# A gated attention block with a quantized feed-forward on one Trainium2 core: the first head's products on another engine, weights unpacked in other gaps, and the last down products spread

## The chip, the core and the metric

The kernel runs on one core of a Trainium2 chip. A core has five engines that work at the same time, each through its own list in order: TensorE (PE, matmuls and transposes into PSUM), VectorE (DVE), ScalarE (ACT), GpSimd (POOL) and SyncE (SP, which issues most DMAs). They wait for one another by semaphores. The metric is device time in microseconds of one execution. Three runs of the kernel before took 936.42, 938.06 and 938.78 us; the median is 938.06.

## The reference

The block has 16 sequences of 256 channels and 512 positions, and two steps with a gate each:

```python
x = x + tanh(g_xattn) * xattn(ctx, ctx, layernorm(x), taps, D, 8)
x = x + tanh(g_ffn) * ffn(layernorm(x), gate_up_packed, gate_up_scales, down_packed, down_scales)
```

`xattn`: for each of 32 heads of 8 channels the products of all pairs of context channels (`k_i * v_j`, both the context) are convolved along the positions with that head's taps, a skip term is added, the result is weighed with the normed input (`q_i`) and summed over `i`. `ffn`: weights of four bits with scales for groups of 128 are unpacked; gate and up (512 to 2 x 1408), `silu(gate) * up`, down (1408 to 512), then a division by the root mean square of the row.

## The kernel before

A head is 128 rows (16 sequences x 8 channels) of 512 positions. Its attention is a causal convolution, done on TensorE with Toeplitz blocks of the taps (`conv`, four output blocks n = 0 to 3, where block n sums n + 1 input blocks). Since the context stands on both sides, products (i, j) and (j, i) are the same and 288 columns hold them all. To keep precision the products exist as a high and a low 16-bit half: `pairs` multiplies (`pair32`), ScalarE rounds (`pairs_high`), `pairs_low` subtracts. In the kernel before, `pairs` and `pairs_low` of all heads are GpSimd's, two calls a head (columns of blocks 0, 1 and of blocks 2, 3). VectorE weighs each output block (`weigh`, three instructions that read the convolution in PSUM), and the terms are summed, for heads 0 to 3 by TensorE (`gather`), later by VectorE (`sum_terms`).

Four heads make a group of 512 rows, and eight groups go through the feed-forward: 22 tiles of gate and up, each in four steps of two matmuls, with a rescale by ScalarE between the steps (`rescale`, L711), since the scales change every 128 inputs. Gate tiles end in `silu` on ScalarE, up tiles in `make_h` on VectorE; `h_high` (ScalarE) and `h_low` (GpSimd) split the product into halves. One h chunk is 128 of the 1408 inner channels, so there are 11, and `down` multiplies each chunk of each head with the down weights in three matmuls. When all 11 chunks of a head are summed in PSUM, `square_y` (ScalarE), `y_scalars` (three small GpSimd instructions), `finish` (VectorE) and `store` (SyncE, two DMAs) complete the head.

The order has two parts. Heads 0 to 3 and the unpacking of weights (`gate_bits` and `gate_values`, `down_bits` and `down_values`, six and three batches, all on VectorE) are written out by hand, engine by engine. From head 4 on a table of ticks decides: `place(tick, stage, ...)`, 88 ticks a group, one step of gate and up in almost every tick, and every engine walks the ticks and takes what is its own. Group g's feed-forward lies beside the attention of the heads of later groups; in the last group's 88 ticks no attention is left. Down products of a group's heads lie in the ticks of the next group; those of the last group, heads 28 to 31, have no next group and follow behind all gate and up tiles. `y_home` says in which PSUM bank a head's sum is kept: `y_sum`, and for heads 29 to 31 the banks of gate and up, free by then.

## Time and profile before

| what | value |
| --- | --- |
| median of three runs | 938.06 us |
| the profiled execution | 938.59 us |
| its span, first to last instruction | 936.8 us |
| TensorE busy | 863.2 us, 92% |
| GpSimd, VectorE, ScalarE busy | 641.6, 623.1, 592.4 us |
| DMA, mean over the span | 68 GB/s |

A row in order of time has the start in us from the span's start, the duration in us, engine, line, operation, what is written and read, the shape and how many instructions stand together; in brackets how long the engine had been idle and what ended that. TensorE's matmuls overlap: a row's duration is longer than the distance of two starts. Line numbers are those of the kernel before.

### The profile page before, as it was taken

To read this page: it belongs to the slowest core of one execution; us is meant where nothing else is said; L and a number is where in the kernel's file an instruction comes from. 1 tells how busy PE (TensorE), PEld (TensorE's weight loads), DVE (VectorE), ACT (ScalarE), POOL (GpSimd) and SP (SyncE) were. 2 spreads that over 40 slices of the span, in tenths; PEclk is the share of its full clock that TensorE was granted. 3 is DMA by queue.
4 is the path that set the end of the run, shared out by engine and by line. 5 is a ranking of instruction groups with operands and counts; after the bars stand their busy time and mean duration, and the time that the engine had idled before them with its cause. 6 is when DMAs were issued, how large, how long until landed. Compare 5 with 4: busy or idle time off the path is not lost.

```text
span 936.8 us, 14160 instructions
## 1 busy us (share of the span) xinstructions
PE 863.2 (92%) x4994; PEld 497.9 (53%) x4994; DVE 623.1 (67%) x1246; ACT 592.4 (63%) x964; POOL 641.6 (68%) x645
## 2 busy tenths in 40 slices
PE   2999677779999999999999999999999999999997
PEld 1889444445555555555555555555555555543443
DVE  6789889877666767677766767777677766511110
ACT  3335366766777776666776776767666766677740
POOL 6766544588888788878887888878887877212121
PEclk9999898999999999999999999999999999999999
DMA  5115010344434333433334442323443320000001
GB/s 160 65 44 113 27 35 14 78 81 81 92 72 84 79 68 81 86 90 88 92 90 92 92 84 69 86 62 78 92 90 87 90 70 12 12 12 13 21 15 42
DMA packets 80117, 64.14 MB, mean 68 GB/s; under 512 B 51312, under 2 KB 61168, under 8 KB 79920
## 3 DMA queue, kind: packets, MB, share of 16 engines
q1 hardware_dynamic: 79040, 61.06, 28.4%
q10 hardware_dynamic: 1008, 2.20, 0.7%
q8 instruction: 39, 0.64, 0.5%
q14 instruction: 30, 0.25, 0.1%
HBM read 54.71 MB, written 8.53 MB: 68 GB/s over the span
## 4 chain that ended last, share of the span: by engine, by line
PE 74%; DVE 11%; ACT 8%; issue 4%; POOL 2%; DMA 1%; SPq 0%; ACTq 0%; POOLq 0%; DVEq 0%
PE conv L536 19%; PE gate_up L557 13%; PE gate_up L559 12%; PE y_sum L587 7%; PE y_sum L586 7%; PE y_sum L585 7%; ACT gate_up L711 3%; ACT pair_hi L679 2%; PE y_sum L513 2%; PE turn_a L482 2%; DVE o_cols L986 2%; DVE z L967 2%; PE turn_b L482 1%; PE gate_up L536 1%; DVE z L970 1%
## 5 line engine op out<-in xcount | busy, mean ns | idle before, releaser
L711 ACT ACTIVATE gate_up<-gate_up,step_scale 128x512 f32<-128x512 f32 x528 | 342.6, 662 | 179.2 <-PE gate_up L559 176.5
L557 PE MATMUL gate_up<-xn_cols,w_gu 128*128 128x512 f16 x704 | 269.4, 383 | 17.5 <-ACT gate_up L711 13.6
L559 PE MATMUL gate_up<-xn_cols,w_gu 128*128 128x512 f16 x704 | 268.5, 381 | 0.0
L536 PE MATMUL conv<-pair_hi,t_in 128*128 128x288 f16 x1184 | 243.9, 290 | 24.5 <-DVE z L975 16.7
L536 PEld LDWEIGHTS conv<-pair_hi,t_in 128*128 128x128 f16 x1184 | 116.1, 99 | 109.3 <-DVE z L975 23.1
L986 DVE TENSOR_REDUCE o_cols<-z 128x128 f32<-128x1280 f32 x112 | 166.3, 1485 | 3.1 <-issue 0.3
L836 POOL TENSOR_TENSOR pair_lo<-pair,pair_hi 128x1152 f16<-128x1152 f32 x64 | 152.6, 2397 | 11.9 <-ACT pair_hi L679 11.8
L810 POOL TENSOR_TENSOR pair<-c_cols 128x1024 f32<-128x1024 f32 x64 | 144.7, 2260 | 18.2 <-ACT c_cols L663 15.1
L1019 DVE SCALAR_TENSOR_TENSOR silu_g<-gate_up,step_scale,silu_g 128x512 f32<-128x512 f32 x88 | 65.8, 747 | 122.8 <-PE gate_up L559 122.8
L967 DVE TENSOR_TENSOR z<-conv,q_cols 128x512 f32<-128x512 f32 x120 | 82.5, 688 | 79.6 <-PE conv L536 79.0
L536 PE MATMUL conv<-pair_lo,t_in 128*128 128x288 f16 x592 | 123.2, 290 | 0.0
L557 PEld LDWEIGHTS gate_up<-xn_cols,w_gu 128*128 128x128 f16 x704 | 69.1, 98 | 99.2 <-ACT gate_up L711 41.0
L559 PEld LDWEIGHTS gate_up<-xn_cols,w_gu 128*128 128x128 f16 x704 | 69.3, 98 | 49.1 <-issue 1.3
L868 POOL TENSOR_TENSOR h_odd<-silu_g,packed_gu 128x512 f16<-128x512 f32 x44 | 51.0, 1159 | 63.7 <-ACT packed_gu L719 63.3
L868 POOL TENSOR_TENSOR h_even<-silu_g,h_even 128x512 f16<-128x512 f32 x44 | 51.0, 1159 | 60.0 <-ACT h_even L719 59.5
L701 ACT ACTIVATE silu_g<-gate_up,step_scale 128x512 f32<-128x512 f32 x88 | 60.7, 690 | 46.9 <-PE gate_up L559 43.4
L679 ACT ACTIVATE pair_hi<-pair 128x1152 f16<-128x1152 f32 x64 | 74.2, 1162 | 2.3 <-POOL pair L812 2.3
L536 PEld LDWEIGHTS conv<-pair_lo,t_in 128*128 128x128 f16 x592 | 58.8, 99 | 15.7
L585 PE MATMUL y_sum<-w_dn,h_even 128*128 128x512 f16 x176 | 66.7, 379 | 0.0
L586 PE MATMUL y_sum<-w_dn,h_even 128*128 128x512 f16 x176 | 66.7, 379 | 0.0
L587 PE MATMUL y_sum<-w_dn,h_even 128*128 128x512 f16 x176 | 66.7, 379 | 0.0
L970 DVE TENSOR_TENSOR z<-conv,q_cols 128x384 f32<-128x384 f32 x120 | 65.8, 549 | 0.0
(145 smaller groups left out, 1232.6 us busy)
## 6 DMA issues: line engine op xcount, KB each, us to landing
c_cols<-ctx_columns SPq DMA_DIRECT2D x24, 384.0 KB, 4.5
q_cols<-x_columns SPq DMA_DIRECT2D x24, 384.0 KB, 5.7
c_in<-ctx SPq DMA_DIRECT2D x64, 128.0 KB
t_in<-toeplitz_taps SPq DMA_DIRECT2D x32, 256.0 KB, 5.9
out<-x SPq DMA_DIRECT2D x64, 128.0 KB
x_in<-x SPq DMA_DIRECT2D x62, 128.0 KB
col_factors<-factor_rows SPq DMA_DIRECT2D x12, 192.0 KB, 5.0
more_factors<-factor_rows SPq DMA_DIRECT2D x12, 192.0 KB, 4.5
```

What stands on the lines that cost most here:

```text
L536: mm = pe.matmul(conv_home(head, n)[:, half, 0:PAIRS], w, m[:, head % 2, 2 * b + half, :], start=(b == 0 and part == 0 and m is pair_hi), ...
L557: pe.matmul(bank, w, xn_cols[:, g % 2, 0, k, :], start=(k == 0), stop=False, skip_group_check=(k > 0))
L559: mm = pe.matmul(bank, w, xn_cols[:, g % 2, 1, k, :], start=False, stop=True, skip_group_check=(k > 0))
L585: pe.matmul(bank, h_at(g, 0, c, rows), w_dn[:, 0, c, :], start=(c == 0), stop=False)
L586: pe.matmul(bank, h_at(g, 0, c, rows), w_dn[:, 1, c, :], start=False, stop=False)
L587: mm = pe.matmul(bank, h_at(g, 1, c, rows), w_dn[:, 0, c, :], start=False, stop=(c == IC - 1))
L711: act.activation(bank, bank, ACT.Copy, scale=step_scale[:, k, up * IC + u:up * IC + u + 1]).then_inc(step_scaled, 1)
L810: pool.tensor_tensor(pair32[:, g, 0:4 * HALF].rearrange("p g (d c) -> p g d c", d=4), spread(first, 0, 4), spread(first, 8, 4), ALU.mult). ...
L836: pool.tensor_tensor(pair_lo[:, head % 2, g, :], pair32[:, g, :], pair_hi[:, head % 2, g, :], ALU.subtract).then_inc(pairs_lo, 1)
L868: pool.tensor_tensor(h_at(g, 1, u, rows), silu_g[:, pair % 2, :], h_at(g, 0, u, rows), ALU.subtract).then_inc(h_lo, 1)
L967: dve.tensor_tensor(spread(first[:, :, 0:HALF], 2 * (HALF + 8), 4), spread(y, HALF, 4), spread(ql, 0, 4), ALU.mult).then_inc(z_filled, 1)
L986: dve.tensor_reduce(o_cols[:, head % 2, n, :].rearrange("p (g c) -> p g c", g=2), z[:, n % 2].rearrange("p g (s c) w -> p g c s w", s=SLOT ...
```

## The change

It has three parts.

The first head's products. `pairs(0, n)` and `pairs_low(0, n)` leave GpSimd's list; VectorE has them as `first_pairs` and `first_low`, the same instructions with the same operands, ahead of and around `stats(1)`. ScalarE takes the first high half before `take_q(0)`, the second behind it, and `scale_rows(1)` behind both.

The unpacking. Calls of `gate_bits`, `gate_values` and `down_bits` move to later places in VectorE's list, mostly from ahead of a weighing to behind it.

The down products of the last two groups. Heads 24 to 27 begin at tick 4 of the last group instead of 8, 21 ticks apart instead of 22, with one chunk every two ticks. Heads 28, 29 and 30 get chunk c at tick 19 + 8c (21, 23), some ticks behind the up step that makes the chunk; head 31 starts at tick 72 when it catches up. Their sums need banks while gate and up still use theirs, so `y_home` gives them the banks of the convolution and of the transposes, which the attention has left; the waits in `down` follow from that.

```diff
-for _n in range(HEADS - QUAD):
+for _n in range(HEADS - 2 * QUAD):
     place_down(GROUP_TICKS * (_n // QUAD + 1) + 8 + HEAD_TICKS * (_n % QUAD), _n, DOWN_CHUNKS, SQUARE_AT, MEAN_AT,
                FINISH_AT)
+LAST_GROUP = GROUP_TICKS * (GROUPS - 1)
 for _i in range(QUAD):
-    place_down(GROUP_TICKS * GROUPS + 8 + IC * _i, HEADS - QUAD + _i, range(IC), IC, IC + 1, IC + 2)
+    place_down(LAST_GROUP + 4 + 21 * _i, HEADS - 2 * QUAD + _i, range(0, 2 * IC, 2), 21, 22, 24)
+for _i in range(QUAD - 1):
+    _first = LAST_GROUP + 19 + 2 * _i
+    place_down(_first, HEADS - QUAD + _i, range(0, 8 * IC, 8), 8 * IC - 7, 8 * IC - 6, 8 * IC - 5)
+place_down(LAST_GROUP + 72, HEADS - 1, [2 * _c if _c < 8 else 17 + 8 * (_c - 8) for _c in range(IC)], 8 * IC - 53,
+           8 * IC - 52, 8 * IC - 51)
...
-            spared = head - (HEADS - QUAD)
-            return sums[:, spared - 1, :] if spared > 0 else y_sum[:, :]
+            return {1: turn_b[:, :], 3: turn_b[:, :], 4: conv_banks[0][:, 0, :], 5: conv_banks[0][:, 1, :],
+                    6: turn_a[:, :]}.get(head - (HEADS - 2 * QUAD), y_sum[:, :])
...
-                    if head <= HEADS - QUAD:
+                    ahead = head - (HEADS - 2 * QUAD)
+                    if ahead <= 0:
                         wait(pe, out_ready, head)
-                    elif head == HEADS - QUAD + 1:
-                        pe.wait_ge(silu_done, GROUPS * IC)
-                        pe.wait_ge(h_ready, GROUPS * IC)
-                if s == 0:
+                    elif ahead == 1:
+                        pe.wait_ge(xn_lo, HEADS)
+                    elif ahead in (2, 3):
+                        pe.wait_ge(out_ready, head - 1)
+                    elif ahead in (4, 5):
+                        pe.wait_ge(z_filled, HEADS * LB * 3)
+                    elif ahead == 6:
+                        pe.wait_ge(x1_ready, HEADS)
+                    else:
+                        pe.wait_ge(out_ready, HEADS - QUAD - 1)
+                if s == 0 or head == HEADS - 1:
                     pe.wait_ge(h_lo, g * IC + c + 1)
...
             make_q(0)
+            pairs_high(0, 0)
             take_q(0)
+            pairs_high(0, 1)
             scale_rows(1)
-            pairs_high(0, 0)
-            pairs_high(0, 1)
...
             q_scalars(0)
-            pairs(0, 0)
-            pairs(0, 1)
-            pairs_low(0, 0)
             q_scalars(1)
-            pairs_low(0, 1)
...
+            def first_pairs(n):
+                if n == 0:
+                    dve.wait_ge(c_cols_ready, 2)
+                g = slice(4 * n, 4 * n + 4)
+                first = c_cols[:, g, 0:HALF]
+                dve.tensor_tensor(pair32[:, g, 0:4 * HALF].rearrange("p g (d c) -> p g d c", d=4),
+                                  spread(first, 0, 4), spread(first, 8, 4), ALU.mult).then_inc(pairs_ready, 1)
+                dve.tensor_tensor(pair32[:, g, 4 * HALF:PAIRS], c_cols[:, g, 0:32], c_cols[:, g, 32:64],
+                                  ALU.mult).then_inc(pairs_ready, 1)
+            def first_low(n):
+                dve.wait_ge(pairs_hi, n + 1)
+                g = slice(4 * n, 4 * n + 4)
+                dve.tensor_tensor(pair_lo[:, 0, g, :], pair32[:, g, :], pair_hi[:, 0, g, :],
+                                  ALU.subtract).then_inc(pairs_lo, 1)
...
+            first_pairs(0)
+            first_pairs(1)
+            first_low(0)
             stats(1)
+            first_low(1)
...
-            gate_bits(0)
-            gate_values(0)
             weigh(0, 0)
...
+            gate_bits(0)
             weigh(0, 2)
...
+            gate_values(0)
             weigh(0, 3)
...
+            weigh(1, 0)
             gate_bits(1)
-            gate_values(1)
-            weigh(1, 0)
...
             split_scales()
+            gate_values(1)
             weigh(1, 3)
...
             weigh(2, 0)
+            weigh(2, 1)
             gate_values(2)
-            weigh(2, 1)
...
             x_low(1)
+            weigh(3, 0)
             gate_values(3)
-            weigh(3, 0)
+            weigh(3, 1)
             down_bits(0)
-            weigh(3, 1)
```

VectorE near the start, before: from the last instruction of `stats(1)` to the first weighing of head 0 (L967).

```order
L953 TENSOR_SCALAR head_small<-head_small 128x1 [waits c_recip]
L1156 TENSOR_REDUCE peaks_at<-gate_scales 128x1 [waits scales_in]
L1158 TENSOR_REDUCE peaks_at<-scales 128x1
L1090 TENSOR_SCALAR packed_gu<-packed_gu 64x512 [waits gu_loaded0]
L1092 TENSOR_SCALAR x<-packed_gu 128x512 [waits bits_done]
L1093 TENSOR_SCALAR x<-packed_gu 128x512
L1096 TENSOR_TENSOR x<-x 128x512 [waits bits_done]
L1106 TENSOR_SCALAR w_gu<-x 128x4x128 [waits bits_done]
L1106 TENSOR_SCALAR w_gu<-x 128x4x128
L1112 TENSOR_SCALAR w_gu<-w_gu 128x4x512 [waits bits_done]
L967 TENSOR_TENSOR z<-conv,q_cols 128x2x4x64 [waits conv_done,q_cols_ready,z_zeroed]
```

VectorE at the same place now, ahead of `stats(1)`: from the last instruction on the taps to the first of `stats(1)`.

```order
L1180 TENSOR_TENSOR h_even<-silu_g,h_even 32x640 [waits k_step]
L973 TENSOR_TENSOR pair<-c_cols 128x4x256 [waits c_cols_ready]
L975 TENSOR_TENSOR pair<-c_cols 128x4x32
L973 TENSOR_TENSOR pair<-c_cols 128x4x256
L975 TENSOR_TENSOR pair<-c_cols 128x4x32
L981 TENSOR_TENSOR pair_lo<-pair,pair_hi 128x1152 [waits pairs_hi]
L948 TENSOR_REDUCE head_small<-c_in 128x1 [waits c_loaded1]
```

The products and the first difference stand in front of `stats(1)`, and the seven unpacking instructions have left this place. Where they went, VectorE now, from `gate_bits(0)` to the fourth weighing of head 0 (L996, L999 and L1004 are a weighing):

```order
L1119 TENSOR_SCALAR packed_gu<-packed_gu 64x512 [waits gu_loaded0]
L1121 TENSOR_SCALAR x<-packed_gu 128x512 [waits bits_done]
L1122 TENSOR_SCALAR x<-packed_gu 128x512
L1125 TENSOR_TENSOR x<-x 128x512 [waits bits_done]
L996 TENSOR_TENSOR z<-conv,q_cols 128x2x4x64 [waits conv_done,o_ready]
L999 TENSOR_TENSOR z<-conv,q_cols 128x2x192
L1004 TENSOR_TENSOR z<-conv,q_cols 128x2x64
L1206 RECIPROCAL gate_zeros<-gate_s 128x66 [waits step_ready]
L1135 TENSOR_SCALAR w_gu<-x 128x4x128 [waits bits_done]
L1135 TENSOR_SCALAR w_gu<-x 128x4x128
L1141 TENSOR_SCALAR w_gu<-w_gu 128x4x512 [waits bits_done]
L996 TENSOR_TENSOR z<-gate_up,q_cols 128x2x4x64 [waits conv_done,o_ready]
```

Four of them stand ahead of the third weighing, three ahead of the fourth. TensorE at the end of the last gate and up, before: the last two steps and the first down products behind them.

```order
L557 MATMUL gate_up<-xn_cols,w_gu 128x512 [waits step_scaled]
L559 MATMUL gate_up<-xn_cols,w_gu 128x512
L557 MATMUL gate_up<-xn_cols,w_gu 128x512 [waits step_scaled]
L559 MATMUL gate_up<-xn_cols,w_gu 128x512
L585 MATMUL y_sum<-w_dn,packed_gu 128x512 [waits h_lo,out_ready]
L586 MATMUL y_sum<-w_dn,packed_gu 128x512
L587 MATMUL y_sum<-w_dn,h_odd 128x512
L585 MATMUL y_sum<-w_dn,packed_gu 128x512 [waits h_lo]
```

TensorE at the same place now, from the last step on (`turn_a`, `y_sum` and `conv` hold the sums of heads 30, 31 and 28):

```order
L565 MATMUL gate_up<-xn_cols,w_gu 128x512 [waits step_scaled]
L567 MATMUL gate_up<-xn_cols,w_gu 128x512
L601 MATMUL turn_a<-w_dn,packed_gu 128x512
L602 MATMUL turn_a<-w_dn,packed_gu 128x512
L603 MATMUL turn_a<-w_dn,h_odd 128x512
L601 MATMUL y_sum<-w_dn,packed_gu 128x512 [waits h_lo]
L602 MATMUL y_sum<-w_dn,packed_gu 128x512
L603 MATMUL y_sum<-w_dn,h_odd 128x512
L601 MATMUL conv<-w_dn,packed_gu 128x512 [waits h_lo]
L602 MATMUL conv<-w_dn,packed_gu 128x512
L603 MATMUL conv<-w_dn,h_odd 128x512
```

Behind the last step stood all 44 chunks; now six stand there, the last four of them for the last chunk of h.

## Rows read from the trace of the kernel before

**Rows 1.** The page's first part: busy us (share), x instructions of each engine.

```profile
PE 863.2 (92%) x4994; PEld 497.9 (53%) x4994; DVE 623.1 (67%) x1246; ACT 592.4 (63%) x964; POOL 641.6 (68%) x645
```

**Rows 2.** Windows: length, busy us of PE, PEld, DVE, ACT, POOL, clock, DMA.

```profile
825.80:901.30 75.50, 71.61 (x314) 28.50 (x315) 11.94 (x17) 57.49 (x100) 17.78 (x25) 1.00 0.05 15
901.30:929.90 28.60, 28.60 (x133) 12.84 (x131) 3.00 (x4) 2.69 (x7) 3.95 (x10) 1.00 0.11 36
```

**Rows 3.** Groups by form, 825.8 to 901.3: busy, mean ns | idle before, releasers.

```profile
L711 ACT ACTIVATE gate_up<-gate_up,step_scale 128x512 f32<-128x512 f32 x68 | 43.3, 666 | 13.2 <-PE gate_up L559 12.3
L557 PE MATMUL gate_up<-xn_cols,w_gu 128*128 128x512 f16 x91 | 34.8, 382 | 4.4 <-ACT gate_up L711 3.8 <-DVE xn_cols L1010 0.6
```

**Rows 4.** In order of time: the last group's first and last step, what follows.

```profile
825.88 0.39 PE L557 MATMUL gate_up<-xn_cols,w_gu 128*128 128x512 f16 x1 [0.58 <-DVE xn_cols L1010]
...
901.10 0.38 PE L559 MATMUL gate_up<-xn_cols,w_gu 128*128 128x512 f16 x1
...
901.52 0.75 DVE L1019 SCALAR_TENSOR_TENSOR silu_g<-gate_up,step_scale,silu_g 128x512 f32<-128x512 f32 x1 [1.89 <-PE gate_up L559]
...
903.01 1.16 POOL L868 TENSOR_TENSOR h_odd<-silu_g,packed_gu 128x512 f16<-128x512 f32 x1 [2.87 <-ACT packed_gu L719]
```

**Rows 5.** In order of time: the last head behind its last product.

```profile
930.09 0.60 ACT L726 ACTIVATE square<-gate_up 128x512 f32<-128x512 f32 x1 [6.43 <-PE gate_up L587]
...
930.85 0.19 POOL L874 TENSOR_TENSOR tile_small<-tile_small,const 128x1 f32<-128x1 f32 x1 [5.97 <-ACT square L726]
...
932.04 0.75 DVE L1025 SCALAR_TENSOR_TENSOR x<-gate_up,tile_small,x 128x512 f32<-128x512 f32 x1 [6.37 <-POOL tile_small L881]
932.82 1.25 SPq L400 DMA_DIRECT2D out<-x  x2
```

**Rows 6.** Windows of the beginning, columns as in rows 2.

```profile
12.30:84.05 71.75, 62.18 (x489) 54.93 (x490) 61.59 (x151) 27.49 (x52) 50.43 (x46) 0.98 0.37 96
84.05:104.80 20.75, 13.57 (x115) 11.92 (x112) 20.41 (x50) 5.98 (x11) 12.19 (x14) 0.97 0.11 32
```

**Rows 7.** In order of time, PE: the convolution of head 4 at 104.80.

```profile
104.80 0.66 PE L536 MATMUL conv<-pair_hi,t_in 128*128 128x288 f16 x2 [5.87 <-DVE z L975]
```

**Rows 8.** In order of time, DVE: the three instructions of one weighing.

```profile
29.84 0.69 DVE L967 TENSOR_TENSOR z<-conv,q_cols 128x512 f32<-128x512 f32 x1 [0.87 <-PE conv L536]
30.45 0.55 DVE L970 TENSOR_TENSOR z<-conv,q_cols 128x384 f32<-128x384 f32 x1
30.91 0.28 DVE L975 TENSOR_TENSOR z<-conv,q_cols 128x128 f32<-128x128 f32 x1
```

**Rows 9.** In order of time, before the first convolution; last, landing of t_in's loads.

```profile
12.32 0.67 DVE L936 TENSOR_REDUCE head_small<-c_in 128x1 f32<-128x512 f32 x1
...
14.12 0.89 SPq L390 DMA_DIRECT2D t_in<-toeplitz_taps  x2
...
15.10 1.16 ACT L679 ACTIVATE pair_hi<-pair 128x1152 f16<-128x1152 f32 x1
...
20.53 0.64 PE L536 MATMUL conv<-pair_hi,t_in 128*128 128x288 f16 x2 [6.83 <-POOL pair_lo L836]
...
DMA to landing us min/median/max: 3.0/3.3/3.7
```

**Rows 10.** In order of time, DVE: the same merge in two unpacked batches.

```profile
18.19 2.74 DVE L1096 TENSOR_TENSOR x<-x 128x512 int32<-128x512 int32 x1
...
40.63 0.69 DVE L1096 TENSOR_TENSOR x<-x 128x512 int32<-128x512 int32 x1
```

**Rows 11.** In order of time: head 1's subtractions, head 0's last sum.

```profile
34.25 2.38 POOL L836 TENSOR_TENSOR pair_lo<-pair,pair_hi 128x1152 f16<-128x1152 f32 x1 [2.33 <-ACT pair_hi L679]
...
36.94 2.37 POOL L836 TENSOR_TENSOR pair_lo<-pair,pair_hi 128x1152 f16<-128x1152 f32 x1
...
37.88 2.21 PE L513 MATMUL y_sum<-z,ident 128*128 128x128 f32 x18
```

**Rows 12.** In order of time, PE: head 1's first sum.

```profile
44.25 3.14 PE L513 MATMUL y_sum<-z,ident 128*128 128x128 f32 x18 [1.98 <-DVE z L975]
```

## The prediction

> **What bounds the kernel now.** I read the page's busy times first, then the busy time of each engine by stage, then the rows in order of time at the two ends that the change touches. TensorE is busy 92% of the span [rows 1], so a change can win only where TensorE waits. It waits at two places of interest: in the last group, where it stops for ScalarE's rescaling, and in the first 105 us, where VectorE is the late one.
>
> **The end.** The last group's gate and up start at 825.88 us and their last matmul at 901.10 [rows 4]. In this stretch there are 314 matmuls in 75.5 us; the stretch after it, 133 of the remaining down products in 28.6 us, is dense [rows 2], 0.2155 us each. At that pitch the 314 need 67.7 us: 7.6 us are lost. Part of it is idle that ScalarE's rescale ends [rows 3]; the rest are small gaps around steps that stand alone, in the half of each 22 ticks that holds no down product. Behind the last matmul come square, three GpSimd scalars, the final product and the store, to 936.8.
>
> *What the change does there.* No product is added. Heads 24 to 27 get one chunk every two ticks instead of eleven in twelve ticks, and of the last four heads' 44 chunks 38 move ahead of the last up step (ten each of heads 28 and 29, nine each of 30 and 31): 114 matmuls. A tick then holds on average 0.43 us of gate and up and some 0.6 us of down work, so a step that comes three ticks after its predecessor finds its rescale (0.66 us [rows 3] and its two hand-overs) done; squares move into ScalarE's idle time (57.5 busy of 75.5 [rows 2]). So 314 + 114 = 428 matmuls at 0.2155 take 92.2 us, and the last step starts at 918.0 if nothing waits. I allow 0.8 us for what stays: some 0.25 for the first ticks, before tick 4 has work between steps, and about 0.15 at each of four places where a square stands before a rescale on ScalarE. That gives 918.8; the bounds are 0 and 4 (half of today's loss comes back).
>
> *The new end.* After the last step only two chunks need no new h (1.3 us). The last h chunk is ready 3.1 us after that step: VectorE starts its product 0.42 behind it, GpSimd ends the low part at 904.17 [rows 4]. So TensorE now stands still for 1.6 us, which the 28.6 us of products used to cover. Then four heads end within 2.6 us (12 matmuls), where they were 7.1 apart (33), and share the small engines. Counted from the last step: head 28's sum is done at 4.0, its square at 4.8; GpSimd needs 1.2 us a head from 930.85 to 932.04 [rows 5], so its scalars are ready at 6.0, 7.2, 8.4 and 9.6. The final products end at 6.8, 8.0, 9.2 and 10.4. SyncE takes 1.25 us for a head's two stores [rows 5], so they are issued by 8.1, 9.3, 10.6 and 11.8; the last of them lands and the kernel ends as now 2.7 us later (934.07 to 936.8), at 14.5. Today 35.7 us follow the last step. Sum: 918.8 + 14.5 = 933.3 against 936.8: **3.5 us less**, between 0.3 and 4.3.
>
> **The beginning.** Between 12.3 and 84.05 VectorE is busy 61.6 of 71.75 us, and from there to 104.8, where TensorE waits 5.87 us for it, 20.4 of 20.75 [rows 6, 7]. So this stage ends when VectorE is through with its list; its 10.2 us of idle are all that can be gained.
>
> *Added.* Four products and two differences on VectorE. No row shows them on this engine; its 128x512 product takes 0.69 us and its 128x128 one 0.28 [rows 8], so 1.07 ns an element and 0.14 fixed, so 128x1024 is 1.24 and 128x1152 is 1.37: 2 x (1.24 + 0.28 + 1.37) = 5.8 us. Ends: 5.2 if each begins some 0.1 before the last one ends, as in those rows, and 6.4 if the long ones cost twice and two and a quarter times the 0.69. I take 5.8. 10.2 - 5.8 leaves 4.4 us at the most.
>
> *Gained first.* TensorE's first convolution starts at 20.53, released by GpSimd's low half [rows 9]. With VectorE free at 12.32, the first pairs end at 13.8, ScalarE's high half (1.16) at 15.0, the second pairs meanwhile at 15.3, the low half at 16.7. The taps, issued at 14.12 with 3.0 to 3.7 us to landing [rows 9], come at 17.1 to 17.8: they are late next. TensorE starts 3.0 us earlier.
>
> *Given back.* Unpacking of the first batch, today ahead of the first weighing, now stands between the second and third, and third and fourth. These instructions and GpSimd's do not run side by side: the merge of the bits took 2.74 us beside GpSimd's subtraction, and 0.69 with GpSimd quiet [rows 10]. GpSimd's two subtractions for head 1 (34.25 and 36.94 [rows 11]) come 3 us earlier, at about 31.3 and 34.1 to 37, exactly over the moved gate_values(0): it starts at about 32.3 and its first and last instruction each wait for one of them. The fourth weighing then ends at about 39.2 instead of 36.6. TensorE's sum that needs it, at 37.88 today [rows 11], would have started at 34.9: a stall of 4.3 us, after which the first rows would run at the lower clock level as they do behind today's stall at 44.25, 3.14 against 2.21 us for 18 [rows 11, 12]. In return that stall goes, 1.98 us and some 1.6 of slow rows, since weigh(1, 0) now stands ahead of gate_bits(1). In the last head before the loop gate_values(3) and down_bits(0), today in gaps of VectorE before a weighing, stand behind one: about 2 us later at add_attention(2), from where VectorE never rests. Sum: -3.0 + 4.3 + 1.6 - 2.0 - 1.6 = -0.7 for TensorE, then +2.0 for VectorE: 1.3 us lost, where the count of idle allows 4.4 gained. Which of the long GpSimd instructions a VectorE instruction meets later depends on tenths of a microsecond, so I take **0**, with ends -4.4 and +3.
>
> The rule that speaks against this part is in the Trainium skill, "SBUF — State Buffer", section "Who interferes with whom": a VectorE instruction with two SBUF inputs or in a two-port mode and a GpSimd instruction that reads SBUF exclude each other, and whoever issued first keeps the port for the whole instruction. By that rule the 4.3 us stall is right; if the two only slowed each other, gate_values(0) would end at 33.9 and the stall be 0.5, and this part would gain 4.1 (3.0 - 0.5 + 2.0 + 1.6 - 2.0). The 2.74 us row agrees with the rule.
>
> No load is moved but two: the rest of the gate weights and the down weights are issued on ScalarE's queue one rescale later, about 1 us, and are used tens of microseconds later. No queue of SyncE changes its order ahead of the last group.
>
> **Forecast.** The profiled execution took 938.59 us, its span 936.8; the median of the three shown is 938.06, 0.5 lower. 938.06 - 3.5 - 0 = **934.6**.
>
> **Rivals.**
> *The start passes through* (0.21): GpSimd's long instructions meet weighings, which don't collide with them, and the 3.0 us survive. For it: GpSimd has six instructions less to do for the first head. Against: VectorE's spare 4.4 us. 934.6 - 3 = 931.6.
> *The port eats the start* (0.21): the count by the rows, and one collision more of some 1.2 us: 2.5 us lost. 937.1, which no comparison can tell from no change.
> *The end doesn't fill* (0.08): the waits for rescales stay, half of today's 7.6 us: 934.6 + 3.1 = 937.7.
> *Slower, the chain of h* (0.12): a down product of head 28 stands five ticks behind the up step that its chunk comes from, and now gate and up queue behind it on TensorE. Those five ticks are about 4.9 us. The chain takes 3.1 us from the last step with ScalarE free [rows 4], and 0.7 to 1.2 more with a rescale ahead of h_high. From 4.9 on, each 0.1 us costs 1 us over the ten chunks; with 0.7 over (a square or the scalars of a finished head in the way each time) 7 us: 941.6. Against it: only four squares fall into the group.
> *The forecast* (0.38): 934.6, its own range 933 to 936.5.
>
> **The numbers.** A measurement of this kernel tells no change from 0.3%, 2.8 us: under 935.25 is faster, over 940.9 slower. Faster: 0.25 of the forecast's share, 0.20 of the first rival, 0.05 of the others: 0.50. Slower: 0.11 of the last and 0.02 of the port: 0.13. Same: 0.37. The range reaches into the first rival and past the third: 930.5 to 939.5.
>
> **What would show it.** First convolution at 17 to 18 us, released by the taps. A TensorE wait for z near 35 us, and VectorE rows of gate_values(0) over 2 us; if there is none, the first rival holds. The loop's convolution that started at 104.80 within 3 us of that. In the last group 428 matmuls in about 93 us, with waits for L711's successor under 1 us in sum; a repeated wait of the down line for GpSimd's h means the slower rival. One 1.6 us gap after the last step, and some 14.5 us from that step to the end. The prediction is wrong if the last group isn't longer by 15 to 20 us while what follows it shrinks by 21, or if the beginning moves by more than 4.4 us.

## The result, and the profile after

The changed kernel takes 940.98 us (median of nine runs, 938.91 to 943.67), the kernel before 937.23 beside it (nine runs, 936.01 to 939.2): 1.0037 of the time before, 95% interval 1.0027 to 1.0047. It is slower, by 3.5 us, where 934.6 was forecast. The profiled execution took 941.98 us, its span is 939.0.

The page's busy line of the changed kernel:

```profile
PE 863.8 (92%) x4994; PEld 502.3 (53%) x4994; DVE 632.4 (67%) x1252; ACT 593.2 (63%) x964; POOL 631.6 (67%) x639
```

Against [rows 1], six instructions have gone from GpSimd to VectorE. GpSimd is 10.0 us less busy, VectorE 9.3 us more, though the six were priced at 5.8 us there: the first sign of waiting on VectorE that the profile counts as busy time.

**The end won 2.8 us.** Windows of the changed kernel, the last group up to its last step and the rest of TensorE's work (columns as in [rows 2]); then two groups of the first stretch; then rows in order of time.

```profile
830.80:923.50 92.70, 92.65 (x429) 41.76 (x430) 11.83 (x16) 58.98 (x100) 17.75 (x25) 1.00 0.04 12
923.50:929.05 5.55, 4.09 (x19) 1.48 (x16) 0.82 (x2) 2.31 (x6) 2.01 (x4) 1.00 0.15 47
```

```profile
L727 ACT ACTIVATE gate_up<-gate_up,step_scale 128x512 f32<-128x512 f32 x68 | 44.0, 660 | 31.3 <-PE gate_up L567 31.1
L565 PE MATMUL gate_up<-xn_cols,w_gu 128*128 128x512 f16 x91 | 34.5, 379 | 0.6 <-DVE xn_cols L1039 0.6
```

```profile
830.85 0.39 PE L565 MATMUL gate_up<-xn_cols,w_gu 128*128 128x512 f16 x1 [0.58 <-DVE xn_cols L1039]
...
923.15 0.38 PE L567 MATMUL gate_up<-xn_cols,w_gu 128*128 128x512 f16 x1
...
923.63 11.43 SPq L408 DMA_DIRECT2D out<-x  x10
...
926.27 0.39 PE L601 MATMUL conv<-w_dn,packed_gu 128*128 128x512 f16 x1 [1.44 <-POOL h_odd L884]
...
929.15 0.75 DVE L1054 SCALAR_TENSOR_TENSOR x<-conv,tile_small,x 128x512 f32<-128x512 f32 x1 [4.84 <-POOL tile_small L897]
...
932.45 0.75 DVE L1054 SCALAR_TENSOR_TENSOR x<-y_sum,tile_small,x 128x512 f32<-128x512 f32 x1 [0.35 <-POOL tile_small L897]
```

The idle that ScalarE's rescale ended on the gate and up line, 3.8 us in [rows 3], is gone: only the 0.6 us ahead of the first step are left. From the first step to the last it is 92.3 us for the 428 matmuls. Behind the last step TensorE stands still once, for GpSimd's low half, and four final products follow 1.1 us apart. From the first step of the group to the end of the span it is 108.15 us (830.85 to 939.0) against 110.92 before [rows 4, 5].

**The beginning lost 5.0 us.** Two instructions of every head serve as marks: `turn_out(h)`, in which TensorE transposes the attention of head h, and `add_attention(h)`, in which VectorE adds it to the input. The last group starts 4.97 us later than in [rows 4], and all of that is there early: `turn_out(7)` is 5.0 us late, and from there to head 31 the distance does not change. Windows of the beginning, up to `add_attention(2)` (88.96 now, 84.05 before) and from there to the convolution that answers to [rows 7]; then three rows of TensorE.

```profile
12.30:88.96 76.66, 67.50 (x527) 59.30 (x528) 70.09 (x156) 27.10 (x51) 45.19 (x43) 0.98 0.35 92
88.96:110.10 21.14, 12.72 (x76) 10.92 (x73) 20.80 (x51) 5.84 (x11) 8.66 (x10) 0.80 0.09 26
```

```profile
17.14 0.66 PE L544 MATMUL conv<-pair_hi,t_in 128*128 128x288 f16 x2 [3.72 <-DMA t_in<-toeplitz_taps]
...
38.88 1.42 PE L521 MATMUL y_sum<-z,ident 128*128 128x128 f32 x10 [3.52 <-DVE z L1004]
...
110.10 0.66 PE L544 MATMUL conv<-pair_hi,t_in 128*128 128x288 f16 x2 [3.68 <-DVE z L1004]
```

VectorE is busy 70.09 us up to `add_attention(2)`, 8.5 more than in [rows 6]. The added work is 5.6 of that (two products of 1.20 and 0.27 us and a difference of 1.35 us, twice); the other 2.9 us, net, are instructions that took longer. Its idle time fell from 10.16 to 6.57 us. So 5.6 + 2.9 - 3.6 = 4.9 us.

Several of these instructions stand just ahead of `add_attention(2)` (L1024). VectorE and GpSimd of the changed kernel, from the first instruction of `down_bits(0)` on:

```profile
82.85 0.28 DVE L1073 TENSOR_SCALAR h_even<-h_even 128x256 int32<-128x256 int32 x1
83.05 2.39 POOL L826 TENSOR_TENSOR pair<-c_cols 128x1024 f32<-128x1024 f32 x1 [3.25 <-ACT c_cols L679]
83.05 0.29 DVE L1074 TENSOR_SCALAR h_even<-h_even 128x256 int32<-128x256 int32 x1
83.25 2.33 DVE L1068 TENSOR_SCALAR h_even<-h_even 128x256 int32<-128x256 int32 x1
85.40 0.50 POOL L828 TENSOR_TENSOR pair<-c_cols 128x128 f32<-128x128 f32 x1
85.51 0.54 DVE L1070 TENSOR_SCALAR h_even<-h_even 128x256 int32<-128x256 int32 x1
85.86 2.30 POOL L826 TENSOR_TENSOR pair<-c_cols 128x1024 f32<-128x1024 f32 x1
85.97 3.08 DVE L1079 TENSOR_TENSOR h_even<-h_even 128x256 int32<-128x256 int32 x2
88.12 0.64 POOL L828 TENSOR_TENSOR pair<-c_cols 128x128 f32<-128x128 f32 x1
88.96 0.74 DVE L1024 SCALAR_TENSOR_TENSOR x<-turn_a,head_small,x_in 128x512 f32<-128x512 f32 x1
```

`down_bits(0)` takes 6.1 us here. In the kernel before it took 3.0 (78.99 to 81.95). There its first instruction waited for the end of one difference, and the last was through before GpSimd's product began:

```profile
78.22 2.38 POOL L836 TENSOR_TENSOR pair_lo<-pair,pair_hi 128x1152 f16<-128x1152 f32 x1
...
78.99 1.76 DVE L1044 TENSOR_SCALAR h_even<-h_even 128x256 int32<-128x256 int32 x1
...
81.28 0.75 DVE L1050 TENSOR_TENSOR h_even<-h_even 128x256 int32<-128x256 int32 x2
...
82.59 2.25 POOL L810 TENSOR_TENSOR pair<-c_cols 128x1024 f32<-128x1024 f32 x1 [2.00 <-ACT c_cols L663]
```

### The profile page after: what moved, and what is told of

The parts are those of the page before. It is cut to its first block, busy times and chain, and to the rows that moved or that the text cites. A ratio compares the mean times of both kernels' runs of the same rounds, so it can differ in the third digit from the quotient of the medians.

```text
span 939.0 us, 14160 instructions
## 1 busy us (share of the span) xinstructions
PE 863.8 (92%) x4994; PEld 502.3 (53%) x4994; DVE 632.4 (67%) x1252; ACT 593.2 (63%) x964; POOL 631.6 (67%) x639
## 4 chain that ended last, share of the span: by engine, by line
PE 70%; DVE 13%; ACT 8%; issue 5%; POOL 2%; DMA 1%; ACTq 0%; POOLq 0%; DVEq 0%
PE conv L544 17%; PE gate_up L565 13%; PE gate_up L567 12%; PE y_sum L602 6%; PE y_sum L603 6%; PE y_sum L601 6%; ACT pair_hi L695 3%; ACT gate_up L727 3%; DVE z L996 2%; DVE o_cols L1015 2%; PE turn_a L490 2%; DVE z L999 1%; PE turn_b L490 1%; POOL pair L826 1%; PE gate_up L544 1%
## 5 line engine op out<-in xcount | busy, mean ns | idle before, releaser
L565 PE MATMUL gate_up<-xn_cols,w_gu 128*128 128x512 f16 x704 | 269.0, 382 | 14.2 <-ACT gate_up L727 10.7
L826 POOL TENSOR_TENSOR pair<-c_cols 128x1024 f32<-128x1024 f32 x62 | 140.1, 2259 | 23.9 <-ACT c_cols L679 20.8
L852 POOL TENSOR_TENSOR pair_lo<-pair,pair_hi 128x1152 f16<-128x1152 f32 x62 | 146.7, 2380 | 11.6 <-ACT pair_hi L695 11.5
L996 DVE TENSOR_TENSOR z<-conv,q_cols 128x512 f32<-128x512 f32 x120 | 82.5, 687 | 78.6 <-PE conv L544 78.3
L565 PEld LDWEIGHTS gate_up<-xn_cols,w_gu 128*128 128x128 f16 x704 | 69.1, 98 | 87.0 <-ACT gate_up L727 29.1
L999 DVE TENSOR_TENSOR z<-conv,q_cols 128x384 f32<-128x384 f32 x120 | 65.8, 548 | 0.0
L602 PE MATMUL y_sum<-w_dn,h_even 128*128 128x512 f16 x154 | 58.4, 379 | 0.0
L603 PE MATMUL y_sum<-w_dn,h_even 128*128 128x512 f16 x154 | 58.4, 379 | 0.0
L601 PE MATMUL y_sum<-w_dn,h_even 128*128 128x512 f16 x154 | 58.4, 379 | 0.0
```

Of the source, the lines that this page charges most:

```text
L565: pe.matmul(bank, w, xn_cols[:, g % 2, 0, k, :], start=(k == 0), stop=False, skip_group_check=(k > 0))
L601: pe.matmul(bank, h_at(g, 0, c, rows), w_dn[:, 0, c, :], start=(c == 0), stop=False)
L602: pe.matmul(bank, h_at(g, 0, c, rows), w_dn[:, 1, c, :], start=False, stop=False)
L603: mm = pe.matmul(bank, h_at(g, 1, c, rows), w_dn[:, 0, c, :], start=False, stop=(c == IC - 1))
L826: pool.tensor_tensor(pair32[:, g, 0:4 * HALF].rearrange("p g (d c) -> p g d c", d=4), spread(first, 0, 4), spread(first, 8, 4), ALU.mult). ...
L852: pool.tensor_tensor(pair_lo[:, head % 2, g, :], pair32[:, g, :], pair_hi[:, head % 2, g, :], ALU.subtract).then_inc(pairs_lo, 1)
```

## The experiments

Three theories, two of them on the beginning. *Theory 1*: the loss comes from where the unpacking stands, beside GpSimd's long instructions, which VectorE has to wait for. *Theory 2*: VectorE is late by the 5.6 us of work that it took over, wherever the unpacking stands. *Theory 3* is on the end: it hangs on the last gate-and-up product and the stores.

| kernel | time / before (95%) | add_attention(2) | turn_out(31) | from there to the end |
| --- | --- | --- | --- | --- |
| before | 1 | 84.05 | 814.34 | 122.5 |
| changed | 1.0037 (1.0027 to 1.0047) | 88.96 | 819.31 | 119.7 |
| e1_tail_only | 0.9971 (0.9961 to 0.9981) | 83.02 | 811.98 | 119.6 |
| e2_tail_pairs | 0.9984 (0.9972 to 0.9996) | 85.01 | 814.87 | 119.8 |
| e3_head3_old | 1.0025 (1.0012 to 1.0037) | 87.04 | 818.38 | 119.7 |
| e4_tail_moves | 1.0058 (1.0043 to 1.0073) | 90.34 | 821.46 | 119.6 |
| e5_first_batch | 0.9967 (0.9955 to 0.9979) | 81.38 | 812.05 | 119.8 |
| e6_two_batches | 0.9962 (0.9949 to 0.9974) | 81.88 | 811.43 | 119.7 |
| e7_cut_after | 0.9955 (0.9938 to 0.9972) | 82.23 | 813.24 | 119.9 |
| e8_cut_tail | 0.9937 (0.9922 to 0.9952) | 81.84 | 808.67 | 119.8 |
| e9_one_back | 1.0004 (0.9991 to 1.0017) | 87.05 | 819.27 | 119.8 |
| e10_end | 0.9955 (0.9941 to 0.9968) | 81.57 | 809.99 | 119.3 |
| e11_values0 | 0.9915 (0.9901 to 0.9928) | 78.37 | 808.53 | 120.0 |
| e12_best | 0.9895 (0.9879 to 0.9912) | 77.37 | 807.04 | 119.1 |

The last three columns are us of each one's profiled execution. The beginning of e1 is that of the kernel before, so its 83.02 against 84.05 shows that this column carries about 1 us of chance. The meetings differ with the same code: the merge of `gate_bits(2)` took 2.89 us in the kernel before (at 59.58) and 0.69 in e1 (at 58.97). A single execution can also lie off its kernel's median: the spans of e9's and e7's are 2.4 and 1.5 us above it, those of e1's and e8's 1.3 and 1.2 below.

### The parts apart: e1, e2, e4

e1 is the kernel before with the diff's first three pieces (the order of the down products, their banks and waits). e2 adds the first head's pairs on VectorE; e4 has the moved unpacking instead and leaves the pairs with GpSimd. Against the changed kernel, one of the five places in e2 where unpacking goes back, and the calls that e4 lacks:

```diff
+            gate_bits(0)
+            gate_values(0)
             dve.wait_ge(z_zeroed, 1)
             weigh(0, 0)
```

```diff
-            first_pairs(0)
-            first_pairs(1)
-            first_low(0)
             stats(1)
-            first_low(1)
```

> The kernel before with only the new places of the down products of the last two groups (the end of the change), its beginning as before. Every theory takes the gain at the end to be its own: 2.8 us from the start of the last group to the end of the span, by the two traces, so 2.8 us less than before, 934.4 where before is 937.2. Should it come out at more than 936, then the end's gain hung on the new beginning, and the loss is not all at the start. add_attention(2) on VectorE should stand at 84.0 us as before, the last group should start at 825.9, and from its last gate-and-up product to the end of the span there should be 15.9 us.

> The new end, and the first head's pairs on VectorE, but the unpacking where it stood in the kernel before. Theory 1 (the loss comes from where the unpacking now stands, beside GpSimd's long products): add_attention(2) stands within 1.5 us of before's 84.05, the time is 1.5 to 3.5 us less than before. Theory 2 (the 5.8 us of work that VectorE took over make it late wherever the unpacking stands): add_attention(2) stands near 89, the time is 1 to 3 us more than before.

> The new end, and the unpacking in its new places, but the first head's pairs on GpSimd as before. Theory 1 (the places of the unpacking cost the 5 us): add_attention(2) stands 3 to 5 us behind before's 84.05, the time is 0.2 to 2.2 us more than before. Theory 2 (the work that VectorE took over costs them): add_attention(2) within 1 us of before, the time 2 to 3.5 us less than before.

e1 took 935.4 us, 2.7 us less by its ratio: the end keeps its gain without the rest, and the last column is at least 2.5 us less in every kernel that has the new end. With the pairs alone (e2) `add_attention(2)` is 1 us later than before, not 5, and the time 1.5 us less: theory 2 falls as the cause of the loss, though by themselves the pairs cost 1.2 us (e2 against e1, by the ratios). With the moved unpacking alone (e4) it is 6.3 us later, and the time 5.4 us more than before by its ratio, more than theory 1 had said. So the moves lose it, and in their company the pairs on VectorE are worth 2 us (changed against e4).

### Which move: e3, e6, e9, e5

e3 puts the fourth head's order back, e9 only `gate_values(2)`, e6 both, e5 the second batch as well. Against the changed kernel, the fourth head (e3, e6, e5), the third head (e9, e6, e5) and the second batch (e5):

```diff
+            gate_values(3)
             weigh(3, 0)
-            gate_values(3)
+            down_bits(0)
             weigh(3, 1)
-            down_bits(0)
```

```diff
             weigh(2, 0)
+            gate_values(2)
             weigh(2, 1)
-            gate_values(2)
```

```diff
+            gate_bits(1)
+            gate_values(1)
             weigh(1, 0)
-            gate_bits(1)
...
             split_scales()
-            gate_values(1)
```

> The whole change but for the part in the fourth head: gate_values(3) and down_bits(0) stand ahead of weigh(3, 0) and weigh(3, 1) again, as before. Theory 1, in its narrow form (the loss arises where down_bits(0) meets GpSimd's two products, 6.1 us against 3.0): 3 to 5 us come back, add_attention(2) stands at 84 to 86, the time is 1 to 3 us less than before. In its wide form (every moved unpacking costs some): 1 to 3 us come back, 936 to 939 where before is 937.2. Theory 2 (the work that VectorE took over): nothing comes back, add_attention(2) at 88 to 89 and 3.5 us more than before.

> The new end, the first head's pairs on VectorE, and of the unpacking only the first batch (gate_bits(0), gate_values(0)) in its new place; the later batches stand as before. Theory 1 (each later batch that was moved meets a long GpSimd product): add_attention(0) at 47.3 as in the changed kernel (before 49.5), and the 2 us stay: add_attention(2) at 82 to 83, the time 3 to 5 us less than before. If the start's gain is eaten anyway by the chance of which products meet (the beginning is a chain of such meetings): add_attention(2) at 84 to 86, 0.5 to 2.5 us less. Theory 2 (VectorE is late by the work it took over): add_attention(2) at 88, 2 us more than before.

> As the run with the first batch moved, and the second batch (gate_bits(1) behind weigh(1, 0), gate_values(1) behind the scales) moved too; gate_values(2), gate_values(3) and down_bits(0) as before. In the trace of the changed kernel the second batch's instructions met nothing (0.75 and 0.69 us at 52.49 and 53.27), so theory 1: add_attention(1) at 64.5 to 65.5 (66.7 before, 67.0 after), add_attention(2) at 82 to 83.5, the time 3 to 5 us less than before. With the chance of meetings as the rule: add_attention(2) at 84 to 87, 0 to 2.5 us less. Theory 2: add_attention(2) at 87 to 89.

> The changed kernel with one line put back: gate_values(2) ahead of weigh(2, 1) as before; the fourth head's order stays changed. The run with the fourth head's order put back gained 1.4 us on the changed kernel, the one with this line put back too 5.7 more. Theory 1a (this one move is the cause: gate_values(2) meets GpSimd's product at 63.4, and the later meetings follow from the shift): add_attention(1) at 64 to 65, add_attention(2) at 82 to 84, the time 2.5 to 4 us less than before. Theory 1b (the fourth head's new order costs its 3 us of lock wait by itself, as the trace of the changed kernel reads: down_bits(0) 6.1 us against 3.0): add_attention(1) at 64 to 65 but add_attention(2) at 85 to 87, the time within 1.5 us of before.

With both put back (e6), `add_attention(2)` stands at 81.88 and 3.6 us are won, as theory 1 said. With either move alone it stands at 87.0: in these executions the two cost 5.2 us each by themselves and 7.1 together. By the ratios against e6 the fourth head's order alone (e9) costs 3.9 us, the move of `gate_values(2)` alone (e3) 5.9, both 7.0. My first reading, that the fourth head's order costs the loss by itself, is right as far as it goes (e9), but putting only it back regains 1.1 us and misses the 84 to 86 of the narrow form (e3), since the move of `gate_values(2)` brings about such meetings by another way: it waits 2 us for a product itself, and shifted by that, later instructions meet others. By stages, from `add_attention(0)` to (1) it takes 17.6 us in e6 and e9, without that move, and 19.5 in e3 and the changed kernel, with it; from there to `add_attention(2)` 17.6 in e6, 20.4 in e3, 22.2 in e9 and 22.0 in the changed kernel. e9, VectorE and GpSimd ahead of `add_attention(2)`:

```profile
80.93 0.28 DVE L1073 TENSOR_SCALAR h_even<-h_even 128x256 int32<-128x256 int32 x1
80.96 2.37 POOL L826 TENSOR_TENSOR pair<-c_cols 128x1024 f32<-128x1024 f32 x1 [2.55 <-ACT c_cols L679]
81.13 2.34 DVE L1074 TENSOR_SCALAR h_even<-h_even 128x256 int32<-128x256 int32 x1
83.28 0.50 POOL L828 TENSOR_TENSOR pair<-c_cols 128x128 f32<-128x128 f32 x1
83.39 0.54 DVE L1068 TENSOR_SCALAR h_even<-h_even 128x256 int32<-128x256 int32 x1
83.75 2.29 POOL L826 TENSOR_TENSOR pair<-c_cols 128x1024 f32<-128x1024 f32 x1
83.85 2.33 DVE L1070 TENSOR_SCALAR h_even<-h_even 128x256 int32<-128x256 int32 x1
...
87.05 0.74 DVE L1024 SCALAR_TENSOR_TENSOR x<-turn_a,head_small,x_in 128x512 f32<-128x512 f32 x1
```

Three equal instructions that take 0.28 us with GpSimd quiet take 2.34, 0.54 and 2.33 us, each to the end of one GpSimd instruction. e5 and e6 can't be told apart, so the second batch's move is worth nothing that these runs can show.

### Take GpSimd's length away: e7, e8

The product is cut to a quarter of its columns for heads 2 to 4, in the changed kernel (e7) and in the kernel with the new end alone (e8); `pairs_low` likewise. Three quarters of these heads' pairs are left out, and every wait stays.

```diff
                 g = slice(4 * n, 4 * n + 4)
+                if 2 <= head <= OPEN:
+                    g = slice(4 * n, 4 * n + 1)
                 first = c_cols[:, g, 0:HALF]
```

> The changed kernel, with GpSimd's pair products and pair_lo differences of heads 2 to 4 cut to a quarter of their columns (three quarters of these pairs are left out; every wait stays). To be read against the kernel with the new end alone and the same cut. Theory 1 (VectorE loses its time waiting for GpSimd's long instructions): with the cut VectorE's gate_values(2), the last row of gate_bits(3) and down_bits(0) fall from 2.80, 2.78 and 6.1 us to about 0.8, 0.7 and 1.8, and the changed kernel comes within 1.5 us of the other, where without the cut it was 5.6 us behind. Theory 2 (the work that VectorE took over): it stays 4 to 6 us behind.

> The kernel with the new end alone (beginning as before), with the same cut of GpSimd's products of heads 2 to 4 to a quarter (three quarters of these pairs are left out). The other half of the comparison: theory 1 takes it to gain less from the cut than the changed kernel does, 1 to 3 us against 5 to 7, as its VectorE met fewer long products (2.89, 2.36, 3.06 us rows). Theory 2: both gain the same.

Without the cut the changed kernel stands 6.2 us behind e1 by the ratios and 5.9 at `add_attention(2)`. With it, 1.7 us by the ratios (2.1 by the medians, 933.64 and 931.57; the intervals overlap) and 0.4 at `add_attention(2)`. The cut alone won 7.7 us in the changed kernel and 3.2 in the other, where 5 to 7 and 1 to 3 were expected. The changed kernel's VectorE ahead of `add_attention(2)`, now:

```profile
79.63 0.28 DVE L1075 TENSOR_SCALAR h_even<-h_even 128x256 int32<-128x256 int32 x1
79.83 0.28 DVE L1076 TENSOR_SCALAR h_even<-h_even 128x256 int32<-128x256 int32 x1
80.03 0.79 DVE L1070 TENSOR_SCALAR h_even<-h_even 128x256 int32<-128x256 int32 x1
80.75 0.34 DVE L1072 TENSOR_SCALAR h_even<-h_even 128x256 int32<-128x256 int32 x1
81.01 1.30 DVE L1081 TENSOR_TENSOR h_even<-h_even 128x256 int32<-128x256 int32 x2
82.23 0.74 DVE L1026 SCALAR_TENSOR_TENSOR x<-turn_a,head_small,x_in 128x512 f32<-128x512 f32 x1
```

`down_bits(0)` is at 2.6 us instead of 6.1, with the same instructions in the same order: what is left of the waiting lasts as long as the shorter GpSimd instructions. `gate_values(2)`'s first row and the last of `gate_bits(3)` fall from 2.80 and 2.78 us to 1.26 and 1.15 (0.8 and 0.7 expected, 1.8 for `down_bits(0)`). So the length of GpSimd's instructions beside the moved unpacking is the cause of the loss up to this point, not the amount of VectorE's work.

The bound of 1.5 us that I had set is missed by 0.2 (0.6 by the medians), and the two profiled executions lie 4.6 us apart, nearly all of it behind this point. Head 5's `add_attention` is 2.1 us later than in e8: a batch of unpacking ahead of it starts 1.2 us later and takes 7.2 us instead of 6.2, with one wait more. The next 2.4 us go with TensorE's clock. In e7 and in e8, behind a wait of 3.29 us for VectorE, the same matmuls stand between a convolution and the next `turn_out`:

```profile
169.42:180.26 10.84, 9.51 (x42) 5.39 (x43) 8.44 (x10) 6.71 (x11) 4.44 (x3) 0.73 0.59 122
167.28:175.70 8.42, 6.64 (x42) 3.96 (x43) 8.35 (x10) 6.58 (x11) 4.45 (x3) 1.00 0.74 160
```

The granted clock is 0.73 of the higher level (2.4 GHz) in e7 and 1.00 in e8, and the stretch takes 10.84 us and 8.42; a matmul of one shape (L565) took 0.63 us at 170.84 in e7 and 0.38 at 168.03 in e8.

### A better place: e11

```diff
-            gate_values(0)
             weigh(0, 3)
...
             weigh(1, 0)
+            gate_values(0)
             gate_bits(1)
```

> The run with two batches moved (933.95), with gate_values(0) behind weigh(1, 0) instead of ahead of weigh(0, 3). In that run gate_values(0) took 5.2 us at 31.5 beside GpSimd's two pair_lo, and TensorE waited 3.52 us for weigh(0, 3) at 38.1. Theory 1: behind weigh(1, 0), near 37, GpSimd has only short instructions, so gate_values(0) takes 1.4 to 1.5 us, TensorE's 3.5 us go, and add_attention(0) stands 2.5 to 3.5 us earlier (43.2 to 44.2 instead of 46.7). If the beginning passes its gains on: the time 2 to 3.5 us less than that run's, 930.5 to 932. Rival: what waits next (the pairs of the heads that follow, by GpSimd) eats it, add_attention(2) within 1 us of 81.9, the time within 1 us of 933.95.

929.73 us, 8.0 less than before and 4.2 less than e6. `gate_values(0)` in e6, beside GpSimd's two differences, and TensorE's wait for the weighing behind it:

```profile
30.82 2.37 POOL L852 TENSOR_TENSOR pair_lo<-pair,pair_hi 128x1152 f16<-128x1152 f32 x1 [1.97 <-ACT pair_hi L695]
...
31.52 2.29 DVE L1135 TENSOR_SCALAR w_gu<-x 128x512 int32<-128x512 int32 x2
...
33.81 2.36 POOL L852 TENSOR_TENSOR pair_lo<-pair,pair_hi 128x1152 f16<-128x1152 f32 x1
33.85 2.88 DVE L1141 TENSOR_SCALAR w_gu<-w_gu 128x2048 f16<-128x2048 f16 x1
...
38.13 3.23 PE L521 MATMUL y_sum<-z,ident 128*128 128x128 f32 x16 [3.52 <-DVE z L1004]
```

and in e11:

```profile
34.15 2.37 POOL L852 TENSOR_TENSOR pair_lo<-pair,pair_hi 128x1152 f16<-128x1152 f32 x1
...
34.20 2.35 DVE L1217 TENSOR_SCALAR step_scale<-gate_s 128x11 f32<-128x11 f32 x1
...
37.73 0.74 DVE L1135 TENSOR_SCALAR w_gu<-x 128x512 int32<-128x512 int32 x2
38.50 0.70 DVE L1141 TENSOR_SCALAR w_gu<-w_gu 128x2048 f16<-128x2048 f16 x1
```

The batch falls from 5.2 to 1.4 us and TensorE's 3.52 us wait is gone. The second difference of GpSimd (34.15) now holds up an instruction of eleven elements per partition, L1217, which takes 2.35 us instead of the 0.15 of e6. VectorE has no pause from there to `add_attention(0)`, which comes 2.2 us sooner and not 3.5. It passes on: `add_attention(2)` is 3.5 and `turn_out(31)` 2.9 us sooner, and the time a little lower than theory 1 had it. The window up to `add_attention(2)`:

```profile
12.30:78.37 66.07, 61.08 (x489) 54.04 (x490) 62.03 (x157) 27.36 (x52) 40.80 (x40) 1.00 0.41 105
```

VectorE is busy 62.03 us, as long as before [rows 6] and with 5.6 us more work; its idle time is 4.04 us.

### The end: e10, e12

e10 is e6 with both of these edits (SyncE then issues only the first half of these four heads), e12 is e11 with the first.

```diff
-place_down(LAST_GROUP + 72, HEADS - 1, [2 * _c if _c < 8 else 17 + 8 * (_c - 8) for _c in range(IC)], 8 * IC - 53,
+place_down(LAST_GROUP + 72, HEADS - 1, [2 * _c if _c < 7 else 25 if _c < 10 else 33 for _c in range(IC)], 8 * IC - 53,
...
+            for head in range(HEADS - QUAD, HEADS):
+                act.wait_ge(out_ready, head + 1)
+                act.dma_start(rows_of(out, head, 1),
+                              x1[64:128, head % X1_SLOTS, :]).then_inc(stored[head % X1_SLOTS], 16)
```

> The run with two batches moved (933.95), with two edits at the end, to be read in separate stretches. First: chunks 7 and 8 of the last head's down products stand behind the last gate-and-up product instead of ahead of it. If the end hangs on the last product (theory 3: its chain of gate, h and h_low runs while the six matmuls fill the gap of 1.44 us), the last gate-and-up product stands 1.3 us earlier in the last group (91.0 us behind the group's first instead of 92.3) and the finish of the last head too. Rival: the h_low of the chunk before the last is not ready, or the clock falls, and nothing is gained. Second: the second half of each of the last four heads is stored from ScalarE's DMA queue. If the stores' issue on one queue (0.6 us each) is the limit, the end comes 0.6 to 1.2 us sooner behind the last finish (933.2 to 939.0 in the changed kernel, 5.8 us); if the transfer of the last megabyte is, it stays within 0.3. Together 931.5 to 932.7 by theory, 933.9 by the rivals.

> The run with gate_values(0) behind weigh(1, 0) (929.7), with chunks 7 and 8 of the last head's down products behind the last gate-and-up product. In the run that moved these chunks the stretch from turn_out(31) to the last gate-and-up product was 0.8 us shorter (103.05 against 103.83), and the end behind it was not. If the two gains add up: 928.9, and the last gate-and-up product 103.0 us behind turn_out(31). Rival: the order of the last steps is another, a wait for ScalarE's rescaling takes the 0.8 us, and the time stays within 0.3 of 929.7.

The stretch from `turn_out(31)` to the last gate-and-up product is 0.8 us shorter in both (103.05 and 103.04 against 103.83 and 103.84), not 1.3, and TensorE's gap behind it shrinks from 1.44 to 0.24 us. In e10's trace:

```profile
913.04 0.38 PE L567 MATMUL gate_up<-xn_cols,w_gu 128*128 128x512 f16 x1
...
916.24 0.39 PE L601 MATMUL conv<-w_dn,packed_gu 128*128 128x512 f16 x1 [0.24 <-POOL h_odd L888]
```

The second queue brings nothing: the last store is issued 1.7 us behind the start of the last final product instead of 2.6, but from that start to the end it is 6.8 us in e10 and 6.5 in e6. So the issue on one queue does not limit the end. e10's time, 933.26 us, can't be told from e6's, and 931.5 to 932.7 was expected. e12 took 928.19 us (927.91 to 928.37), the lowest of all: 9.8 us less than before by its ratio. Its interval overlaps with that of e11.

## Why the prediction was wrong

**The end** went as predicted, and a term of it was mis-sized. 428 matmuls took 92.3 us; the residual of 0.8 us was 0.1, as the squares delayed no step. The gap behind the last step was 1.6 us as forecast (1.44 of it idle by the profile; from start to start it is 1.82, less one pitch of 0.2155). The last store was issued 11.9 us behind that step (11.8 forecast). But the kernel ends 3.94 us behind the last issue, not the 2.7 taken from [rows 5]. Four heads' stores now leave within 5 us, which may be the reason; no run tests it. So 15.85 us instead of 14.5, and 2.8 us won instead of 3.5. The waits for the rescale did go, and no wait for h appeared in the group, so the third and the fourth rival are out.

**The beginning** is the step that failed: "I take 0". By the trace it is +5.0, outside its ends of -4.4 and +3, and beyond the 4.4 us that the prediction had named as a sign of being wrong. The terms around the first head were right: first convolution at 17.14, released by the taps, 3.4 us sooner (3.0 forecast); 5.6 us of added work (5.8); the wait for the fourth weighing 3.52 us at 38.88 (4.3 forecast at about 35); the wait at 44.25 [rows 12] is gone. `add_attention(0)` is 2.05 us sooner than before (47.48 against 49.53).

What failed stands behind it: from there to `add_attention(2)` the changed kernel takes 7.0 us more than the kernel before (41.48 against 34.52), where the sum has one term, "about 2 us later at add_attention(2)". That term leaves out the move of `gate_values(2)`, which met a product (2.80 us at 63.41); with it put back (e9) the way to `add_attention(1)` is 1.9 us shorter. And it takes `down_bits(0)` behind a weighing at its duration in the kernel before. I did not look which GpSimd instruction stands there. It met both products of the next head, and the last of `gate_bits(3)`, not moved itself, a difference (2.78 us). From `add_attention(1)` to (2) it is 4.6 us more than before.

Against its own row count, which said 1.3 lost, the prediction then took 0, because the meetings hang on tenths of a microsecond. They do, as e1 shows, but not evenly: places of which the trace showed what they cost were given up for places that nobody had looked at. The second rival ("the port eats the start", one collision more) had the mechanism and half the size. The first was right that weighings don't collide with GpSimd's long instructions; the moved unpacking did.

The rule of the Trainium skill that I had set against the change, "SBUF — State Buffer", section "Who interferes with whom" (the shared port is held for a whole instruction, and whoever issued first blocks the other), agrees with the rows shown here: a wait ends with one GpSimd instruction, and shrinks with its length (e7). It agrees in the other direction too: in the changed kernel GpSimd's product at 66.49, begun while VectorE's L1141 (66.25, 0.83 us) was under way, took 2.71 us instead of 2.25.

The changed kernel's time rose by 3.5 us (the ratio) where the two profiled spans differ by 2.2. The trace of the kernel before is one of its longer executions: its span of 936.8 stands against a median of 935.7 over the 63 executions measured beside the experiments. The changed kernel's 939.0 is the median of its nine. So the medians differ by 3.3.

What stays open is how much of the loss in another execution would fall on which meeting, since each kernel has one trace, and what TensorE's clock adds to each time.

## What to carry to other kernels

Price a moved VectorE instruction at the place where it will stand: list GpSimd's instructions over that stretch. For each unpacking instruction that starts during one, count what is left of that GpSimd instruction, and for the next in the batch the next GpSimd instruction whole. Not all of VectorE's work waits like this: in the changed kernel the three instructions of a weighing (78.10 to 79.43) took 0.67, 0.54 and 0.27 us beside a GpSimd difference (77.41, 2.39 us). A batch of short VectorE instructions belongs where GpSimd waits or has only small ones; such a place (e11) was worth more here than the whole change. When the size of a term hangs on chance but its sign does not, keep the sign.

## What the runs showed that I had not expected

- Two busy queues take turns. Beside GpSimd's list of long and short products, VectorE's equal instructions took 2.34, 0.54 and 2.33 us (e9): each of them waits for the GpSimd instruction that got in between. A batch can pay once for each GpSimd instruction in its stretch, not once in all.
- A small instruction waits as long as a large one: 128x11 elements took 2.35 us (L1217 in e11), as the same instruction did in the kernel before (2.34 us at 37.00).
- The moves are not additive: 5.2 and 5.2 us apart, 7.1 together at `add_attention(2)` (5.9, 3.9 and 7.0 in time). By the rows, a delay shifts what stands behind it onto or off the other engine's instructions.
- In the window 88.96 to 110.10, in which TensorE waited 1.74, 2.54 and 3.68 us, the mean granted clock was 0.80 of the higher level (2.4 GHz); the stretch that answers to it before had one long wait, at its end, and 0.97 [rows 6, 7]; there the low stretch comes behind that wait, 0.82 from 104.80 to 130.00. The way from `add_attention(2)` to `turn_out(31)` is the same in both traces, 730.3 us.
